# Decoder layer: rows normalised by ScalarE, context transposed by the caller, correlations between two halves of a transposition

### What is the reference?

```python
x = x + mixing(layernorm(x))                   # the stage of the change
x = x + xattn(layernorm(x), ctx_4096, ...)     # 32 heads of 128
x = x + ffn(layernorm(x))                      # 4-bit weights, 512 -> 1376 -> 512

def mixing(x):                                 # per row of 512
    f = rfft(x)
    corr = irfft(f * conj(f))                  # circular autocorrelation
    weights, delay = top_k(corr, 6)
    p = softmax(weights)
    return sum(p[i] * roll(x, -delay[i]) for i in range(6))
```

### What was edited?

The four passes that normalise two pairs of tiles move from VectorE (subtract, multiply) to ScalarE (`Identity` with a scale and a bias per row); VectorE makes the bias with one small operation. A new semaphore tells ScalarE that scale and bias are there, and VectorE waits for ScalarE's last reading before it makes the next ones. The context comes from the caller as 128 x 4 x 2048, transposed on the host; its high half is written by ScalarE and its low half by GpSimd straight into `cT`, and its transposes on TensorE and their evictions are gone. TensorE runs the low half of the late piece's transposes after the correlations, not before, and the inverse transform waits for one half's eviction per tile; ScalarE evicts that low half between the two tiles of the correlations.

```diff
                     for k in range(2))
         stats, mv = sb("mix_stats", [P, 2 * QT, 6]), sb("mix_mean_var", [P, 2 * QT, 2])
         var, rstd, guess = sb("mix_var", [P, 2 * QT]), sb("mix_rstd", [P, 2 * QT]), sb("mix_guess", [P, 2 * QT])
+        offset = sb("mix_offset", [P, 2 * QT])
         x1 = g.x1
-        idle = [g.gu_int[:, :, :, :].rearrange("p j b n -> p (j b n)")[:, k * 2048:(k + 1) * 2048] for k in range(5)]
+        idle = [g.gu_int[:, :, :, :].rearrange("p j b n -> p (j b n)")[:, k * 2048:(k + 1) * 2048] for k in range(3)]
 
         def stream(u):
             st = Core()
             if u == 0:
 
-                st.raw = g.gu_raw[:, :, :].rearrange("p b n -> p (b n)").bitcast(F32).rearrange("p (t n) -> p t n", t=QT)
+                st.raw = g.gu_raw[:, :, :].rearrange("p b n -> p (b n)").bitcast(F32).rearrange("p (k n) -> p k n", k=KT)
             else:
-                st.raw = idle[4].bitcast(F32).rearrange("p (t n) -> p t n", t=QT)
+                st.raw = idle[2].bitcast(F32).rearrange("p (k n) -> p k n", k=KT)
             st.xn = sb(f"xn{u}", [P, QT, D])
             st.expc = st.xn
             st.xs1 = sb(f"xs1_{u}", [P, 2, QT, D], F16)
-            st.xs2, st.xsc = (idle[2 * u + k].rearrange("p (a t n) -> p a t n", a=2, t=QT) for k in range(2))
+            st.xs2 = idle[u].rearrange("p (a t n) -> p a t n", a=2, t=QT)
             st.rowsT = sb(f"rowsT{u}", [P, 2, KT, QC], F16)
             st.spec = sb(f"spec{u}", [P, KT, QC])
             st.sq = sb(f"sq{u}", [P, KT, QC])
...
 
             st.ln2, st.ln2_hi, st.ln2_lo, st.t2, st.t2_out = (
                 sem(f"m{u}_{x}") for x in ("ln2", "ln2_hi", "ln2_lo", "t2", "t2_out"))
-            st.landed, st.scaled, st.c_hi, st.c_lo, st.tc, st.tc_out = (
-                sem(f"m{u}_{x}") for x in ("landed", "scaled", "c_hi", "c_lo", "tc", "tc_out"))
+            st.landed, st.scaled, st.c_hi, st.c_lo = (
+                sem(f"m{u}_{x}") for x in ("landed", "scaled", "c_hi", "c_lo"))
             return st
 
         streams = [stream(u) for u in range(2)]
         s_fwd, s_inv, s_x0, s_x1, s_x = (sem(f"m_{x}") for x in ("fwd", "inv", "x0", "x1", "x"))
         s_ident, s_edge = sem("m_ident"), sem("m_edge")
-        s_chain = sem("m_chain")
+        s_chain, s_scaled = sem("m_chain"), sem("m_scaled")
 
         def other(u):
 
...
         @block.sync
         def _(sp):
             xv = d["x"].rearrange("b s d -> (b s) d").rearrange("(t p) d -> p t d", p=P)
-            cv = d["ctx_4096"].rearrange("b s d -> (b s) d").rearrange("(t p) d -> p t d", p=P)
+            cv = d["ctx_T"]
             sp.dma_start(x1[:, 0:QT, :], xv[:, 0:QT, :]).then_inc(s_x0, 16)
             sp.dma_start(fwd[:, :, :, :], d["fwd"]).then_inc(s_fwd, 16)
             sp.dma_start(x1[:, QT:2 * QT, :], xv[:, QT:2 * QT, :]).then_inc(s_x1, 16)
             sp.dma_start(inv[:, :, :, :], d["inv"]).then_inc(s_inv, 16)
             sp.dma_start(x1[:, 2 * QT:, :], xv[:, 2 * QT:, :]).then_inc(s_x, 16)
             for u, st in enumerate(streams):
-                sp.dma_start(st.raw[:, :, :], cv[:, bass.ds(first_tile(u, 0), QT), :]).then_inc(st.landed, 16)
+                sp.dma_start(st.raw[:, :, :], cv[:, :, tokens(u, 0)]).then_inc(st.landed, 16)
             for c in range(NQ - 1):
                 for u, st in enumerate(streams):
                     sp.wait_ge(st.c_lo, c + 1)
-                    sp.dma_start(st.raw[:, :, :], cv[:, bass.ds(first_tile(u, c + 1), QT), :]).then_inc(st.landed, 16)
+                    sp.dma_start(st.raw[:, :, :], cv[:, :, tokens(u, c + 1)]).then_inc(st.landed, 16)
 
             sp.wait_ge(streams[1].dftw, BK * NQ)
             load_weight(sp, g, 0, 0)
...
                                        ALU.subtract).then_inc(sn.ln1_lo, 1)
                 if front:
                     pool.wait_ge(st.c_hi, c + 1)
-                    pool.tensor_tensor(st.xsc[:, 1, :, :], st.raw[:, :, :], st.xsc[:, 0, :, :],
+                    pool.tensor_tensor(g.cT[:, 1, :, tokens(u, c)], st.raw[:, :, :], g.cT[:, 0, :, tokens(u, c)],
                                        ALU.subtract).then_inc(st.c_lo, 1)
 
             half_turns(pool, half)
 
         @block.tensor
         def _(pe):
-            def turn(low16, xs, split, at, done):
-
-
-                for a in range(2):
+            def turn(low16, xs, split, at, done, passes=(0, 1)):
+
+
+                for a in passes:
                     for t in range(QT):
                         if t == 0 or at[t] is not at[t - 1]:
                             pe.wait_ge(split[a], at[t])
...
                     sw = streams[w]
                     pe.wait_ge(sw.tw_hi, cb + 1)
                     pe.wait_ge(sw.tw_lo, cb + 1)
-                    turn(sw.low16, sw.xsc, (sw.c_hi, sw.c_lo), [cb + 1] * QT, sw.tc)
                 if front:
                     u, cf = front
                     st = streams[u]
...
                 if late:
                     v, cl = late
                     sl = streams[v]
-                    if back:
-                        pe.wait_ge(sw.tc_out, 2 * cb + 2)
-                    turn(other(v).low16, sl.xs1, (sl.ln2_hi, sl.ln2_lo), [cl + 1] * QT, sl.t2)
+                    turn(other(v).low16, sl.xs1, (sl.ln2_hi, sl.ln2_lo), [cl + 1] * QT, sl.t2, passes=(0,))
                 if front:
                     if is_turn(n, 1):
                         pe.wait_ge(s_inv, 16)
...
                                 mm = pe.matmul(st.low[:, t, :], st.pw[:, a, k, rows], inv[:, b, k, :],
                                                start=(m == 0 and k == 0), stop=(m == 2 and k == 1))
                         mm.then_inc(st.correlated, 1)
+                if late:
+                    turn(other(v).low16, sl.xs1, (sl.ln2_hi, sl.ln2_lo), [cl + 1] * QT, sl.t2, passes=(1,))
                 if back:
-
-                    if late:
-                        pe.wait_ge(sl.t2_out, 2 * cl + 2)
-                    else:
-                        pe.wait_ge(sw.tc_out, 2 * cb + 2)
                     for t in range(QT):
+                        if late:
+                            pe.wait_ge(sl.t2_out, 2 * cl + t + 1)
                         for e in range(2):
                             if t == 0:
                                 pe.wait_ge(sw.y_hi, 2 * cb + e + 1)
...
 
         @block.scalar
         def _(act):
-            def out_T(dst, low16, u, c, done, out):
-                for a in range(2):
-                    act.wait_ge(done, 2 * c + a + 1)
-                    act.activation(dst[:, a, :, tokens(u, c)], low16[:, a, :, :], ACT.Copy).then_inc(out, 1)
+            def out_T(dst, low16, u, c, a, done, out):
+                act.wait_ge(done, 2 * c + a + 1)
+                act.activation(dst[:, a, :, tokens(u, c)], low16[:, a, :, :], ACT.Copy).then_inc(out, 1)
+
+            def normalise(n, at, o, done):
+
+
+                st = streams[at[0]]
+                act.wait_ge(s_scaled, n + 1)
+                for t in range(QT):
+                    ins = act.activation(st.xn[:, t, :], x1[:, first_tile(*at) + t, :], ACT.Identity,
+                                         bias=offset[:, o + t:o + t + 1], scale=rstd[:, o + t:o + t + 1])
+                ins.then_inc(done, 1)
 
             def half(n, front, back, late, first):
                 if back:
                     w, cb = back
                     sw = streams[w]
-                    out_T(g.cT, sw.low16, w, cb, sw.tc, sw.tc_out)
                 if front:
                     u, cf = front
                     st = streams[u]
...
                 if late:
                     v, cl = late
                     sl = streams[v]
+                    normalise(n, late, 0, sl.ln2)
                     act.wait_ge(sl.ln2, cl + 1)
                     act.activation(sl.xs1[:, 0, :, :], sl.xn[:, :, :], ACT.Copy).then_inc(sl.ln2_hi, 1)
                 if front:
...
                 if first:
                     x, cn = first
                     sn = streams[x]
+                    normalise(n, first, QT if late else 0, sn.ln1)
                     act.wait_ge(sn.ln1, cn + 1)
                     act.activation(sn.xs1[:, 0, :, :], sn.xn[:, :, :], ACT.Copy).then_inc(sn.ln1_hi, 1)
                 if late:
-                    out_T(g.xT, other(v).low16, v, cl, sl.t2, sl.t2_out)
+                    out_T(g.xT, other(v).low16, v, cl, 0, sl.t2, sl.t2_out)
 
                 def correlations_out(t):
                     act.wait_ge(st.correlated, QT * cf + t + 1)
...
                     y_hi(1)
                 if front:
                     correlations_out(0)
+                if late:
+                    out_T(g.xT, other(v).low16, v, cl, 1, sl.t2, sl.t2_out)
                 if front:
                     for t in range(1, QT):
                         correlations_out(t)
...
                     act.activation(st.den[:, :], st.den[:, :], ACT.Copy,
```

(18 more changed lines are left out.)

### What does the profiler show before the change?

How to read it: one execution, slowest core, us unless ns; L and a number is a source line. 1 busy time by engine, 2 the same in 40 slices (tenths; PEclk the granted TensorE clock), 3 DMA queues, 4 the chain that set the end, 5 groups by cost and what they waited for, 6 DMA issues and landing times. The chain is left out here.

```text
span 2046.8 us, 39991 instructions
## 1 busy us (share of the span) xinstructions
PE 1968.1 (96%) x17264; PEld 1132.3 (55%) x17264; DVE 1357.4 (66%) x2486; ACT 796.3 (39%) x1245; POOL 359.3 (18%) x253
## 2 busy tenths in 40 slices
PE   5999799999999999999999999999999998889998
PEld 4666455655556555565555655556555565344443
DVE  5888656666666676666666666655565568767776
ACT  3666333333333333333333333333333333445554
POOL 2333200001000000000010000000000001456665
PEclk8999999999999999999999999999999999999999
DMA  4000301211112121211212121210101000100000
GB/s 154 22 22 12 105 22 42 47 58 37 61 28 61 28 61 31 80 53 37 66 28 61 28 61 28 67 46 22 53 17 53 12 12 1 57 1 21 21 11 31
DMA packets 118798, 84.79 MB, mean 41 GB/s; under 512 B 75104, under 2 KB 102496, under 8 KB 118368
## 3 DMA queue, kind: packets, MB, share of 16 engines
q1 hardware_dynamic: 118624, 82.25, 13.9%
HBM read 75.16 MB, written 7.08 MB: 40 GB/s over the span
## 5 line engine op out<-in xcount | busy, mean ns | idle before, releaser
L94 PE MATMUL out_ps<-wo_split,headsT 128*128 128x512 f16 x1536 | 350.6, 380 | 1.0 <-DVE x L1065 1.0
L94 PE MATMUL proj_ps<-xT,wq_split 128*128 128x512 f16 x1536 | 343.7, 380 | 4.3 <-DVE wq_split L1009 3.8
L94 PE MATMUL proj_ps<-wv_split,cT 128*128 128x256 f16 x3072 | 346.5, 273 | 0.0
L94 PE MATMUL proj_ps<-cT,wk_split 128*128 128x512 f16 x1536 | 342.0, 379 | 2.3 <-DVE qT L1017 2.1
L94 PEld LDWEIGHTS proj_ps<-wv_split,cT 128*128 128x128 f16 x3072 | 295.4, 98 | 36.6
L783 POOL TENSOR_TENSOR bias<-bias,mask 128x512 f32<-128x512 f32 x64 | 85.5, 1337 | 1063.4 <-DMA bias<-in_fside_Bx32xSxS 1063.4
L94 PEld LDWEIGHTS proj_ps<-xT,wq_split 128*128 128x128 f16 x1536 | 150.7, 98 | 186.7 <-DVE wq_split L1009 4.3
L94 PEld LDWEIGHTS proj_ps<-cT,wk_split 128*128 128x128 f16 x1536 | 147.6, 98 | 169.0 <-issue 2.6
L94 PEld LDWEIGHTS out_ps<-wo_split,headsT 128*128 128x128 f16 x1536 | 139.7, 98 | 183.1 <-DVE x L1065 43.3
L1017 DVE SCALAR_TENSOR_TENSOR kT<-proj_ps,kT 128x512 f16<-128x512 f32 x128 | 88.5, 692 | 221.3 <-ACT kT L925 221.3
L1498 DVE SCALAR_TENSOR_TENSOR part<-group_ps,gu_scale,part 128x512 f32<-128x512 f32 x220 | 160.7, 747 | 74.4 <-PE group_ps L1401 35.0
(11 more groups left out here) (153 smaller groups left out, 2323.8 us busy)
## 6 DMA issues: line engine op xcount, KB each, us to landing
bias<-in_fside_Bx32xSxS SPq DMA_DIRECT2D x64, 256.0 KB, 3.9
room<-in_L_xattn_Wq SPq DMA_DIRECT2D x16, 512.0 KB, 3.8
room<-in_L_xattn_Wk SPq DMA_DIRECT2D x16, 512.0 KB, 4.8
room<-in_L_xattn_Wv SPq DMA_DIRECT2D x16, 512.0 KB, 6.8
room<-in_L_xattn_Wo SPq DMA_DIRECT2D x16, 512.0 KB, 7.8
gu_raw<-in_gu_q SPq DMA_DIRECT2D x11, 512.0 KB, 4.8
out<-x SPq DMA_DIRECT2D x16, 256.0 KB, 2.0
x<-in_x SPq DMA_DIRECT2D x1, 3072.0 KB, 17.2
```

The source lines that it names most:

```text
L94: mm = eng.matmul(out, lhs(a, k), rhs(b, k), start=(first and n == 0 and m == 0), stop=(last and n == end and m == len(PASSES) - 1))
```

### How fast was the old version?

| | us |
|---|---|
| median of 3 runs | 2047.32 |
| lowest, highest | 2047.17, 2049.68 |
| the profiled execution's own time | 2048.8 |
| its span in the trace | 2046.8 |
| TensorE busy in the span | 1968.1 (96%) |
| TensorE busy from 120 to 140 us | 18.04 of 20 |
| VectorE busy from 120 to 140 us | 17.45 of 20 |
| ScalarE busy from 120 to 140 us | 13.74 of 20 |
| GpSimd busy from 120 to 140 us | 9.54 of 20 |

### What did the forecast say?

The prediction took a loop in which TensorE and VectorE feed each other, 24.6 us a turn, as the bound. Winning 0.7 us in eight half turns gave 2047.3 - 5.6 = 2041.7 us, range 2036.5 to 2046.5.

### What happened to the run time?

The edit hardly moved the run time (+0.35%).

| | us |
|---|---|
| kernel before, median of 8 runs | 2048.36 (2047.17 to 2050.20) |
| changed kernel, median of 8 runs | 2055.76 (2054.51 to 2056.58) |
| ratio, 95% interval | 1.0035 (1.0024 to 1.0046) |
| profiled execution of the changed kernel, its span | 2056.19, 2054.2 |

What follows compares the result with a forecast made beforehand.

Steps and rivals of the forecast that it cites:

- Transforms 0.7 us earlier once the context's transposes are gone: Between the rows' transposes and the transforms: without the context, transforms start at about 136.7 us, not 137.40, 0.7 us earlier.
- The power sum 0.7 to 0.8 us earlier: On VectorE: without 1.91 us of normalised rows, the sum waits only for the squares, starting some 0.7 to 0.8 us earlier.
- Normalisations of about 0.62 us on ScalarE: On ScalarE: four of about 0.62 us each replace two context evictions of 1.02 us, 0.4 us more in a turn.
- That little of ScalarE's added work would be paid for: Power spectrum's copy moves from 144.8 to about 145.6 us, but VectorE is busy with two products until about then.
- ScalarE reaches the mixed spectra sooner: On ScalarE, with the low half's transposes postponed: it gets to the mixed spectra earlier; no size given.
- The postponed transposes of the low half: On TensorE: these transposes fill a gap before the inverse transform; no size given.
- The sum of 5.6 us from 0.7 us in each of eight half turns: Whole kernel: 0.7 us won in each of eight half turns with a back part, 2047.3 - 5.6 = 2041.7 us.
- That the kernel could end at about 2054 us if the late copy of the power spectrum became the limit: Strongest opposite case: copy 1.7 us later, 0.7 us won, low power half and correlations 1 us later in seven turns; slower 0.11.

### Why was the prediction wrong?

In the mixing stage VectorE adds the squared spectrum once in each half turn. Below, that addition is the power sum, the time from one to the next is a turn, and `MAX8` is VectorE's search for the largest correlations that follows.

**The main cause.** The kernel went from 2048.4 to 2055.8 us because ScalarE, by normalising the rows, delays the high halves that GpSimd's subtractions start from. These subtractions of 2.13 us then start 2.54 us after the power sum and not 0.96 us after it. There they meet two VectorE operations with both inputs in SBUF, the low half of the power spectrum and the first sum of products, which end only after GpSimd does. The two take 2.21 and 1.90 us where they took 0.97 and 0.89. With the subtractions cut to a sixteenth and all of ScalarE's work kept, the same kernel took 2046.6 us (ratio 0.9989), and its turn fell from 25.89 to 23.90 us. With ScalarE's normalisation as the only change the kernel took 2058.5 us against 2049.1; with VectorE's normalisation put back into the changed kernel it took 2047.7 us against 2048.0.

The Trainium skill, "SBUF — State Buffer", section "Who interferes with whom", states that a VectorE instruction with two SBUF inputs contends with a GpSimd instruction that reads SBUF. The same page of the Trainium skill, section "SBUF: two separate sides", adds that the one that starts first keeps the shared pair of ports for the whole instruction and the other is blocked. The traces agree: 2.21 us beside a subtraction, 0.69 us without it, and 0.67 us beside it where one input is in PSUM (a blocked operation ends 0.54 to 0.56 us after GpSimd, a little less than its own 0.69). In the kernel before it also held the other way: GpSimd's second subtraction took 2.58 us and not 2.13 where it started while such a VectorE operation was still under way.

**Transforms 0.7 us earlier once the context's transposes are gone: nearly right.** They start 0.15 us after the last rows instead of 0.76, which is 0.61 us.

**The power sum 0.7 to 0.8 us earlier: nearly right.** From `MAX8` to the next power sum it takes 15.75 us instead of 16.41, which is 0.66 us.

**Normalisations of about 0.62 us on ScalarE: too small.** A pair takes 1.51 us, 0.755 us each, against 0.60 us for a plain copy of the same shape out of PSUM. ScalarE's four cost 3.0 us a turn, where the two context evictions that went away cost 2.04: 1.0 us more, where 0.4 was forecast.

**That little of ScalarE's added work would be paid for: the step that failed.** I held the delayed copy of the power spectrum against VectorE's two products, and there it was nearly right: VectorE waited 0.22 us for it. I did not follow the other reader of ScalarE's delayed output, GpSimd, nor ask what VectorE does while GpSimd works. So a term of the sum was left at next to nothing that measured 1.91 us in each turn, the growth from the power sum to the first `MAX8` (8.23 to 10.14 us). The row that would have warned is in the timeline before: the low half of the power spectrum took 0.97 us and ended 0.55 us after a GpSimd subtraction, where its bare length is 0.69.

**ScalarE reaches the mixed spectra sooner: it did not.** It begins to split them 8.27 us after the power sum (131.35 us) instead of 6.36 (125.72 us), after 1.88 us of waiting for VectorE's late sum of products. The postponed transposes of the low half did go into the gap ahead of the inverse transform, as forecast (131.03 us).

**The sum of 5.6 us from 0.7 us in each of eight half turns: it came out as a loss.** One part of the turn became 0.66 us shorter and the other 1.91 us longer, net 1.25 us longer. From the third power sum (70.11 and 71.30 us) to the eighth (193.22 and 200.77 us) the lag grows from 1.2 to 7.6 us; the ends of the spans differ by 7.4 us.

Even without the contention the sum would have been too large. The changed kernel with the short subtractions has a turn 0.73 us under that of before, but took only 1.4 us less in all. In its trace the transforms of the second turn took 12.65 us, at a granted clock that was at half until about 42 us, against 10.64 us before, where it rose at 38 us; the last 48 matmuls of the transforms took 7.08 us against 5.40, with the clock at 0.50 from 208 to 210 us. With the context's transposes taken off TensorE as the only change, a turn was 0.45 us shorter, but the kernel took 2050.2 us against 2049.1. The transforms of its second turn took 12.67 us. In one later turn they took 12.31 us and not 10.64, and that turn was 1.0 us longer than the one before it. The prediction had no term for the clock. How the rest of the difference divides is open, since each kernel has one trace.

**That the kernel could end at about 2054 us if the late copy of the power spectrum became the limit: nearly the right time, by luck.** The cause was another one. With the power spectrum taken ahead of ScalarE's late rows the kernel took 2057.8 us, no less than the 2055.8 us of the changed one.

What stays open: whether dividing the transposes of the late rows did anything. It was only run together with the other parts. The kernel with context and division took 2047.7 us (ratio 0.9996, interval 0.9986 to 1.0005), the one with the context alone 2050.2 us (1.0005, 0.9995 to 1.0015); the intervals overlap.

### What carries over to other kernels?

When work moves between engines, follow its output to every reader, and look at what else runs at the new time of each. A GpSimd operation of 2 us whose result no one waits for can still stop VectorE if it slides under an operation with two SBUF inputs. In a profile this shows not as idle time but as one instruction whose mean differs from that of its equals, so compare the durations of equal shapes before you add up a critical path. And where TensorE's work gets less, look at its granted clock in the turns after: here the gain of a shorter turn went in part into a few slow ones.

### What did the runs show of the hardware?

- A 128x512 f32 VectorE operation with both inputs in SBUF takes 0.68 to 0.69 us alone. Met by a GpSimd subtraction of 2.13 to 2.17 us it took up to 2.61 us and ended 0.54 to 0.56 us after GpSimd, less than its own length. With one of its inputs in PSUM it took 0.67 us beside the same subtraction.
- ScalarE's `Identity` with a scale and a bias per row took 0.755 us for 128x512 f32 in pairs; its `Copy` of the same shape out of PSUM 0.60 us.
- Eight kernels were traced. The 96 matmuls of the second turn's transforms took 12.34 to 12.67 us in the five in which TensorE stands idle for 0.88 us ahead of them, with the granted clock at half (0.50) until 42 to 43 us, and 10.64 to 10.99 us in the three that fill this time with the context's transposes, where the clock is up when they start or at most 1 us later. Work taken off TensorE there gave nothing back: from the first transposes to the end of these matmuls it took 17.5 to 18.1 us without it and 16.4 to 17.0 us with it.
- From 60 to 200 us the granted clock stayed at 1.00 in the three kernels that transpose the context on TensorE. In three of the five that don't it fell to 0.50 for some us; in two of these this hit the 96 matmuls of one turn, which took 12.31 us instead of 10.64, after idle gaps of at most 0.88 us.
